# Weighting the routed rows before their scatter instead of when they are added, with half of the joining on GpSimd

**Trace summary.** How to read it: one execution, slowest core, us unless ns; L and a number is a source line. 1 busy time by engine, 2 the same in 40 slices (tenths; PEclk the granted TensorE clock), 3 DMA queues, 4 the chain that set the end, 5 groups by cost and what they waited for, 6 DMA issues and landing times.

```text
span 1418.8 us, 21057 instructions
## 1 busy us (share of the span) xinstructions
PE 1286.1 (91%) x6262; PEld 929.6 (66%) x6262; DVE 1124.3 (79%) x2503; ACT 1016.6 (72%) x2106; POOL 407.9 (29%) x408
## 2 busy tenths in 40 slices
PE   6979928899999999999999999999999999788992
PEld 5869915566666656666665665666566666577992
DVE  6967756778896987889698788969878896576774
ACT  4858813787878688787867877686887878466881
POOL 5736644311203032030303203030320300145563
PEclk8989957899999999999999999999999999789997
DMA  9789521101011020101102010210201012033883
GB/s 313 255 284 315 198 65 30 45 6 42 15 43 39 9 50 5 42 15 44 39 11 47 6 42 15 44 39 9 49 6 42 10 44 72 8 118 125 264 280 90
DMA packets 81552, 112.59 MB, mean 79 GB/s; under 512 B 24889, under 2 KB 65011, under 8 KB 73234
## 3 DMA queue, kind: packets, MB, share of 16 engines
q1 hardware_dynamic: 75936, 102.81, 24.6%
q0 software_dynamic: 5504, 8.45, 1.7%
HBM read 68.14 MB, written 26.56 MB: 67 GB/s over the span
## 4 chain that ended last, share of the span: by engine, by line
PE 65%; DVE 9%; ACT 8%; issue 7%; DMA 6%; POOL 3%; SPq 1%; POOLq 0%; DVEq 0%; ACTq 0%
PE bank L1541 7%; PE bank L1543 7%; PE bank L1542 7%; PE bank L1471 7%; PE bank L1518 6%; PE bank L1519 6%; PE bank L1444 4%; DMA sums<-raw 3%; DVE w_hi L1204 2%; POOL x_sorted L650 2%; PE bank L1449 2%; ACT w_hi L837 2%; PE bank L1353 2%; PE bank L1278 2%; PE bank L1555 2%
## 5 line engine op out<-in xcount | busy, mean ns | idle before, releaser
L1204 DVE TENSOR_TENSOR w_hi<-hbuf,w_hi 128x512 fp32r<-128x512 f32 (+3 forms) x640 | 419.9, 657 | 97.4 <-ACT w_hi L837 55.1
L835 ACT ACTIVATE hbuf<-bank 128x512 f32<-128x512 f32 (+3 forms) x640 | 343.0, 536 | 212.1 <-PE bank L1519 98.7
L837 ACT ACTIVATE w_hi<-bank 128x512 fp32r<-128x512 f32 (+3 forms) x640 | 340.1, 531 | 0.0
L1141 DVE TENSOR_REDUCE max_part<-bank 128x1 f32<-128x512 f32 x384 | 260.6, 683 | 23.6 <-PE bank L1471 20.0
L1138 DVE CUSTOM_DVE_ANT_0 bank<-bank,mask_qk 128x128 f32<-128x128 f32 (+3 forms) x256 | 125.1, 492 | 33.0 <-PE bank L1471 32.6
L694 POOL TENSOR_TENSOR k_cross_B<-qk_stage,k_rows_B 64x512 fp32r<-64x512 f32 x32 | 42.3, 1321 | 376.2 <-ACT k_rows_B L786 376.0
L1541 PE MATMUL bank<-w_hi,w_lo 128*65 128x512 f32 (+1 forms) x320 | 127.5, 398 | 20.5 <-DVE w_hi L1204 19.4
L1471 PE MATMUL bank<-w_lo,w_hi 65*128 65x512 f32 (+2 forms) x320 | 138.3, 445 | 2.5 <-DVE max_part L1141 1.6
L657 POOL DMA_INDIRECT y_parts<-xn,row_u x108 | 107.8, 998 | 98.5 <-DVE xn L970 74.0
L1518 PE MATMUL bank<-w_hi,w_lo 67*128 67x512 f32 (+1 forms) x320 | 125.1, 391 | 10.0 <-ACT w_hi L837 6.1
L694 POOL TENSOR_TENSOR xnT_lo<-qk_stage,w_lo 64x512 fp32r<-64x512 f32 x32 | 40.9, 1277 | 305.4 <-ACT qk_stage L794 305.1
(11 more groups left out here) (218 smaller groups left out, 2797.0 us busy)
## 6 DMA issues: line engine op xcount, KB each, us to landing
w_hi<-w_split SPq DMA_DIRECT2D x19, 1024.0 KB
w_lo<-w_split SPq DMA_DIRECT2D x19, 1024.0 KB
xnT<-x_sorted SPq DMA_DIRECT2D x36, 193.5 KB
w_split<-split SPq DMA_DIRECT2D x6, 1024.0 KB, 4.6
qk_stage<-in_L_ffn_W SPq DMA_DIRECT2D x16, 256.0 KB, 6.2
qk_stage<-y_parts SPq DMA_DIRECT2D x16, 256.0 KB, 4.7
xnT_lo<-w_lo SPq DMA_DIRECT2D x8, 512.0 KB, 4.9
xnT_hi<-w_hi SPq DMA_DIRECT2D x8, 512.0 KB, 6.6
```

The costliest lines, as they stand in the source:

```text
L835: act.activation(prob[:, n % 2, 0:width], bank[n % 2][:, 0:width], ACT.Exp, scale=SCALE)
L837: act.activation(prob_hi[:, n % 4, 0:width], bank[n % 2][:, 0:width], ACT.Exp, scale=SCALE)\
L1141: dve.reduce_max(max_part[:, i, part:part + 1], src, axis=AX.X).then_inc(mx_read, 1)
L1204: dve.tensor_tensor(prob_lo[:, n % 2, 0:width], prob[:, n % 2, 0:width], prob_hi[:, n % 4, 0:width].bitcast(F32), ALU.subtract).then_inc(p ...
```

**Old kernel.**

- time, median of 3 runs: 1420.29 us (1417.73 to 1420.73)
- profiled execution: its time, its span: 1420.73 us, 1418.8 us
- PE busy: 1286.1 us, 91% of the span
- VectorE (DVE) busy: 1124.3 us, 79%
- ScalarE (ACT) busy: 1016.6 us, 72%
- GpSimd (POOL) busy: 407.9 us, 29%
- chain that ended last: PE 65%, DVE 9%, ACT 8%, issue 7%, DMA 6%, POOL 3%

**Task.**

```python
x = x + 0.5 * ffn(layernorm(x), ...)
x = x + attn(layernorm(x), w_kv_down, w_kv_up, w_q, w_out)
x = x + 0.5 * ffn(layernorm(x), ...)

def ffn(xf, ...):                       # 8 experts, 2 of them per token, 2 shared ones
    sh = gelu(einsum('td,sdh->sth', xf, sW1) + sb1[:, None, :])
    shared = (einsum('sth,shd->std', sh, sW2) + sb2[:, None, :]).mean(axis=0)
    gates = xf @ rW + rb
    topk_vals, topk_idx = top_k(gates, 2)
    topk_probs = softmax(topk_vals)     # the two shares of a token
    w = sum(topk_probs[:, :, None] * onehot(topk_idx), axis=1)
    h = gelu(einsum('td,edh->eth', xf, W1) + b1[:, None, :])
    y = einsum('eth,ehd->etd', h, W2) + b2[:, None, :]
    return shared + einsum('te,etd->td', w, y)
```

**Modification.** A sorted row gets one more column, which holds the share of its token for that choice. The shares are therefore computed before the first unit's split and before the scatter of x, instead of six units before the end. For each routed unit VectorE copies the shares of its rows aside (four buffers), and where it copied the turned output out of PSUM it now multiplies it by them, so that `y_parts` holds weighted rows. What is loaded back is then only added: in groups 0 and 1 VectorE adds both choices to the residual, 512 columns at a time; in groups 2 and 3 GpSimd adds the two choices to each other and VectorE adds the sum.

```diff
--- before.py
+++ after.py
@@ -92,10 +92,11 @@
     SHARED = S * GROUPS
     ROUTED = (TOP * T - E) // UNIT + E
     NU = SHARED + ROUTED
-    ROW = P + 1
+    ROW = P + 2
+
+    JOINED = 2
     NO_TOKEN = 1 << 20
     SLOTS = 4
-    SHARE_AT = NU - 6
     RAW = 4
     FILLS = 6
     FILL = ROUTED * UT * ROW // FILLS
@@ -182,7 +183,6 @@
         bn = sb("bn", [P, TILES, 6])
         mean_var = sb("mean_var", [P, TILES, 2])
         gate = sb("gate", [P, 7, TILES, E])
-        share = sb("share", [P, TOP, TILES])
         rev = sb("rev", [P, E])
         minus_half = sb("minus_half", [P, TILES])
         euler = sb("euler", [P, TILES])
@@ -264,6 +264,9 @@
             return w_all[:, RAW + e % RAW, :].rearrange("p (h d) -> p h d", d=P)
 
         XS = 3
+
+        SHARES = 4
+        row_share = [stat[:, 1 + i // 2, i % 2 * 4:i % 2 * 4 + UT] for i in range(SHARES)]
         xs = [xnT[:, i * UT * ROW:(i + 1) * UT * ROW].rearrange("p (a c) -> p a c", c=ROW) for i in range(XS)]
         y_tok = [xn[:, i * UT:(i + 1) * UT, :] for i in range(Y_RING)]
         y_back = w_all
@@ -309,7 +312,8 @@
         y_summed = sem("y_summed")
         h_split, weighted, ffn_mm, ffn_added = sem("h_split"), sem("weighted"), sem("ffn_mm"), sem("ffn_added")
         gate_mm, gap_ready, gap_exp = sem("gate_mm"), sem("gap_ready"), sem("gap_exp")
-        share_ready = sem("share_ready")
+        parts_joined = sem("parts_joined")
+        share_ready, share_taken = sem("share_ready"), sem("share_taken")
         b1_mm, b1T_ready = sem("b1_mm"), sem("b1T_ready")
         bn_done = sem("bn_done")
         rows_split = sem("rows_split")
@@ -589,7 +593,7 @@
             for i in range(ROUTED):
                 pool.memset(unit_no[:, i:i + 1], float(i)).then_inc(pool_step, 1)
             for k in range(TOP):
-                pool.iota(x_rows[:, :, k, P:ROW].rearrange("p a o -> p (a o)").bitcast(U32), pattern=[[P, TILES]],
+                pool.iota(x_rows[:, :, k, P:P + 1].rearrange("p a o -> p (a o)").bitcast(U32), pattern=[[P, TILES]],
                           base=k * T, channel_multiplier=1).then_inc(pool_step, 1)
 
             def row_surroundings_A():
@@ -640,6 +644,7 @@
                 pool.tensor_tensor(lo, w2_raw(e), hi.bitcast(F32), ALU.subtract).then_inc(w2_lo_ready, 1)
 
             def scatter_x(f):
+                pool.wait_ge(share_ready, f + 1)
                 for k in range(TOP):
                     pool.wait_ge(placed, 3 * f + 1 + k)
                     if k == 0 and f == 0:
@@ -657,6 +662,12 @@
                     pool.indirect_dma_start(y_parts, bass.IndirectOffsetOnAxis(row_u[:, i, a:a + 1], 0),
                                             y_tok[i % Y_RING][:, a, :], None, bounds_check=TOP * T - 1, oob_is_err=False)\
                         .then_inc(y_scattered[i % Y_RING], 16)
+
+            def join_parts(f):
+                for g in range(JOINED, GROUPS):
+                    pool.wait_ge(y_back_loaded[g], 32 * (f + 1))
+                    pool.tensor_tensor(y_back[:, TOP * g, :], y_back[:, TOP * g, :], y_back[:, TOP * g + 1, :], ALU.add)\
+                        .then_inc(parts_joined, 1)
 
             rstd(0, 0)
             lo_w1(0)
@@ -668,11 +679,12 @@
             lo_w1(1)
             round_w2(1)
             lo_w2(1)
+            second_choice(0)
             scatter_x(0)
-            second_choice(0)
             for i in range(ROUTED):
                 scatter_y(0, i)
             row_surroundings_A()
+            join_parts(0)
             for g in range(GROUPS):
                 rstd(1, g)
             pool.wait_ge(ffn_added, GROUPS)
@@ -718,10 +730,11 @@
             pair_body(PAIRS - 1, last=True)
             for g in range(GROUPS):
                 rstd(2, g)
+            second_choice(1)
             scatter_x(1)
-            second_choice(1)
             for i in range(ROUTED):
                 scatter_y(1, i)
+            join_parts(1)
 
 
         @block.scalar
@@ -906,15 +919,16 @@
 
             def add_routed(f, g):
                 if g == 0:
-                    dve.wait_ge(share_ready, f + 1)
                     dve.wait_ge(ffn_added, GROUPS * f + GROUPS)
                 dve.wait_ge(y_back_loaded[g], 32 * (f + 1))
+                part = resid_flat[:, g * BANK:(g + 1) * BANK]
+                if g >= JOINED:
+                    dve.wait_ge(parts_joined, (GROUPS - JOINED) * f + g - JOINED + 1)
+                    dve.tensor_tensor(part, y_back[:, TOP * g, :], part, ALU.add).then_inc(y_summed, TOP)
+                    dve.wait_ge(y_summed, (GROUPS * f + g + 1) * TOP)
+                    return
                 for k in range(TOP):
-                    for t in range(g * GQ, g * GQ + GQ):
-                        ins = dve.scalar_tensor_tensor(
-                            out=resid[:, t, :], in0=y_back[:, TOP * g + k, (t - g * GQ) * P:(t - g * GQ + 1) * P],
-                            scalar=share[:, k, t:t + 1], in1=resid[:, t, :], op0=ALU.mult, op1=ALU.add)
-                    ins.then_inc(y_summed, 1)
+                    dve.tensor_tensor(part, y_back[:, TOP * g + k, :], part, ALU.add).then_inc(y_summed, 1)
                     dve.wait_ge(y_summed, (GROUPS * f + g) * TOP + k + 1)
 
             def ffn(f):
@@ -930,6 +944,7 @@
                     dve.tensor_copy(b1T, bank[5][:, 0:ALL * HT].rearrange("p (e h) -> p e h", h=HT)).then_inc(b1T_ready, 1)
                 choices(f)
                 first_places(f)
+                shares(f)
                 for u in range(NU):
                     n = f * NU + u
                     dve.wait_ge(y_mm, n - 2 + 1 + CR_Y)
@@ -942,8 +957,6 @@
                                           h_hi[u % 2][:, ht, wide].bitcast(F32), ALU.subtract).then_inc(h_split, 1)
                     if u == 0:
                         other_places(f)
-                    if u == SHARE_AT:
-                        shares(f)
                     if 1 <= u != SHARED:
                         take_output(f, u - 1)
                     for g in RETURN_AT.get(u, []):
@@ -967,8 +980,10 @@
                 dve.wait_ge(y_tok_mm, n + 1)
                 if i >= Y_RING:
                     dve.wait_ge(y_scattered[i % Y_RING], scatters_of(f, i - Y_RING))
-                dve.tensor_copy(y_tok[i % Y_RING].rearrange("p a c -> p (a c)"), bank[5][:, 0:UNIT])\
-                   .then_inc(y_tok_copied, 1)
+                dve.wait_ge(share_taken, n + 1)
+                dve.tensor_tensor(y_tok[i % Y_RING], bank[5][:, 0:UNIT].rearrange("p (a c) -> p a c", c=P),
+                                  row_share[i % SHARES].rearrange("p (a o) -> p a o", o=1).broadcast_to([P, UT, P]),
+                                  ALU.mult).then_inc(y_tok_copied, 1)
 
             def split_rows_of(f, i):
                 m = f * ROUTED + i
@@ -980,9 +995,13 @@
                     dve.wait_ge(y_scattered[i], scatters_of(0, ROUTED - 1 - (ROUTED - 1 - i) % Y_RING))
                 dve.wait_ge(xs_loaded[i % XS], 16 * (sum(j % XS == i % XS for j in range(ROUTED)) * f + i // XS + 1))
                 dve.scalar_tensor_tensor(out=row_u[:, i, :],
-                                         in0=xs[i % XS][:, :, P:ROW].rearrange("p a o -> p (a o)").bitcast(U32),
+                                         in0=xs[i % XS][:, :, P:P + 1].rearrange("p a o -> p (a o)").bitcast(U32),
                                          scalar=float(NO_TOKEN), in1=unfilled[:, i * UT:(i + 1) * UT],
                                          op0=ALU.min, op1=ALU.max)
+                if i >= SHARES:
+                    dve.wait_ge(y_tok_copied, m - SHARES + 1)
+                dve.tensor_copy(row_share[i % SHARES], xs[i % XS][:, :, P + 1:ROW].rearrange("p a o -> p (a o)"))\
+                   .then_inc(share_taken, 1)
                 dve.tensor_tensor(xnT_lo[:, cols], bank[4][:, 0:UNIT], xnT_hi[:, cols].bitcast(F32), ALU.subtract)\
                    .then_inc(xs_split, 1)
 
@@ -1035,8 +1054,9 @@
                 ex = stat[:, 4, :]
                 link(dve.tensor_scalar(stat[:, 3, :], ex, 1.0, None, ALU.add))
                 link(dve.reciprocal(stat[:, 5, :], stat[:, 3, :]))
-                link(dve.tensor_scalar(share[:, 0, :], stat[:, 5, :], 0.5, None, ALU.mult))
-                dve.tensor_tensor(share[:, 1, :], ex, share[:, 0, :], ALU.mult).then_inc(share_ready, 1)
+                share = [x_rows[:, :, k, P + 1:ROW].rearrange("p a o -> p (a o)") for k in range(TOP)]
+                link(dve.tensor_scalar(share[0], stat[:, 5, :], 0.5, None, ALU.mult))
+                dve.tensor_tensor(share[1], ex, share[0], ALU.mult).then_inc(share_ready, 1)
 
             n_units, first, first_row, last, end_row = (by_expert[:, i, :] for i in range(5))
             n_tokens = bank[5][:, P:P + E]
```

**Effect.** The edit hardly moved the run time (+0.43%).

The changed kernel took 1426.07 us (median of 4 runs, 1425.2 to 1427.69) against 1419.01 us for the kernel before (4 runs, 1417.33 to 1420.73): a ratio of 1.0043, interval 1.0028 to 1.0058. It is slower, by 7.1 us between the medians and 6.1 us by the ratio. Single executions of one kernel spread over more than 10 us here, so medians and stretches within a trace are compared, not two spans.

What follows compares the result with a forecast made beforehand. It took the chain from VectorE's first places to GpSimd's row scatters to bound routing and TensorE the routed units. Its terms, +1.6 +0.4 -1.3 -1.9, sum to -1.2 us; it expected 1419.3 us, within 1415.5 to 1423.5.

Steps and rivals of the forecast that it cites:

- its sum of -1.2 us: Whole kernel: +1.6 at routing, +0.4 in routed units, -1.3 on the way into attention, -1.9 at the end.
- The step that failed: Kernel's end: with transfers landing until about 1412, group 3's join and addition end near 1414, about 1.9 us earlier.
- The second step: Into attention: GpSimd's joins precede the first rstd; group 0 comes no earlier, group 1 about 1.3 us earlier.
- The third: Routing start: four small VectorE operations delay scatter and first split, +1.6 us in all; routed units add +0.4 us.
- +0.4 for the units: Routed units: a three-column copy each, output copy becomes a multiplication; TensorE sets the pace, so +0.4 us.
- GpSimd's power of 2.9 us for the shares: Routing start: 2.94 us moved ahead of the first scatter, into GpSimd's idle time, ending before the first places.
- The strongest way to the other side: Slowed GpSimd joins delay rstd and last store, later scatter delays row loads: 1424.5 us; slower by over 0.2%: 0.23.

**Why the prediction was wrong.**

The forecast was 1419.3 us, a gain of about 1 us (its sum of -1.2 us, taken from 1420.29, gives 1419.1); the kernel took 1426.07 us against 1419.01. The main cause is that joins were given to GpSimd at all: with every addition left on VectorE and the rest of the change kept, the kernel took 1419.16 us, with the joins beside it on the same chip 1426.81 us. In the traces of those two, 4.5 of the 7.7 us between them lie behind the last addition, where every engine waits for GpSimd's closing drain.

The step that failed is the end. The prediction's sum stopped at the last addition and took 1.9 us off there, as if the span ended a fixed time behind it. The additions did come sooner: from the first load back to the end of the last addition it is 13.33 us before and 11.93 after, a gain of 1.4. What was left out is that GpSimd closes its part of the program with a drain, a closing instruction that ends 7.8 us behind its last work and for which all engines wait. Before, it ran from the end of the last scatter at 1401.5 to 1409.3, out of sight. With a join as GpSimd's last instruction, ended at 1415.0, it ends at 1422.85, and SyncE, through at 1418.3, waits 4.7 us for it; before, that wait was 0.2 us. This was shown in the kernel before, with none of the change in it: a memset of 0.10 us on GpSimd after the last addition made it take 1425.11 us, and a bare wait of GpSimd for the last addition, with no instruction behind it, 1425.95 us, against 1420.07 us. With the joins of the second feed-forward alone put back on VectorE the changed kernel took 1419.7 us. It stood in the trace of the kernel before, in the sequencers' instructions of the closing line: GpSimd's drain from 1397.5 for 11.763 us, 4 us of them the last scatters.

The second step is the joins of the first feed-forward. The prediction saw that they stand ahead of rstd, but let the normalised group 0 come no later and counted 1.3 us of gain at group 1, for which TensorE waits. From the first load back to TensorE's transposes of group 0 it is 12.51 us before, 14.24 with the joins and 10.36 without them; to those of group 1 it is 17.23 us before (186.74 to 203.97), 17.33 with the joins and 14.18 without them (186.26 to 200.44). So there was no gain at group 1, and 3 us were to be had: GpSimd comes to rstd only after the last load has landed and both joins are done, and VectorE waits for that. With these joins alone put back on VectorE the kernel took 1421.99 us (ratio 1.0013 to the kernel before, against 1.0043 with them), some 4 us less, known to within 3; of the 3.15 us of lead in the traces without and with any joins, 2.04 were left at the second loads back.

The third is a term that was too small: the routing, put at +1.6 us for both feed-forwards together, for the shares' small operations ahead of the row scatter, and +0.4 for the units. That GpSimd's power of 2.9 us for the shares would be hidden, and that the small operations would cost some 0.8 us in a feed-forward, held: from the last rstd to the first scatter it is 14.03 us before and 14.75 after. But the second feed-forward as a whole, from that rstd to the first load back, took 161.7 to 161.9 us in three traces of kernels without the change and 163.8 to 165.8 in five with it, about 3 us more where 1.0 was counted. The shares are 0.7 of it. The rest lies in the scatters (from the first of them to the first unit's load of rows 44.0 us in the three, 44.2 to 46.8 in the five) and in the units (from there to the first load back 103.8 to 104.0 and 104.1 to 106.1), in parts that differ from trace to trace; what causes it was not isolated and stays open. For the first feed-forward the same loss can't be told: the first load back was issued between 184.2 and 186.7 us without the change and between 185.8 and 187.0 with it.

Counted by these stretches in the kernels' traces: about 0 for the way into attention, some 3 us lost in the second feed-forward, 1.4 gained in the last additions and 4.5 lost behind them, about 6 us, against 6.1 by the ratio and 7.1 between the medians. The change without joins comes out level (ratio 0.9992, interval 0.9980 to 1.0004): in its trace the quicker additions save 3.1 us into attention and 1.7 at the end, and the second feed-forward's routing takes 3.4 back.

The strongest way to the other side that the prediction named was joins, slowed beside a busy VectorE, that hold up rstd and the last store, with a later scatter behind them, at 1424.5 us. It was right that rstd is held up, but by joins of 1.26 us each that were not slowed, and the later scatter is a part of the 3 us lost in the second feed-forward. The last addition came no later, though the very last join took 1.55 us; and of the 4.5 us behind it this way says nothing. That its time lies near the measured one is in good part luck.

**What to carry to other kernels.**

An engine that is idle near the end is not free: look up when each engine closes its part of the program, in the sequencers' instructions of the last line, before giving it late work. An estimate from the rows of the changed kernel: SyncE was through at 1418.3, so GpSimd's last instruction would have had to end by about 1418.3 - 7.85, or 1410.5, to cost nothing there; its last join ended at 1415.0, 4.5 us later. Before, GpSimd finished 17 us before the end, and the 0.69 us of VectorE time that a join saves were not worth giving that up. And work given to an engine that runs in program order is paid by everything that stands behind it there: with a join that waits for the last load ahead of the first group's rstd, the first group waits for the last load too.

**What the runs showed of the hardware.**

GpSimd's closing drain took 7.82 us although the engine had been idle for 15 us before it, 7.95 us begun with a memset of 0.10 us, and 7.8 to 7.9 us counted from the end of a join or a scatter. The other engines' drains had no such time: those of VectorE and SyncE took 17 and 13 ns, and those of TensorE (0.6 us) and ScalarE (2.4 us), issued while the engine's last instructions ran, ended within 0.1 us of them (in the kernel before at 1395.4 and 1390.3, the last instructions at 1395.35 and 1390.27). The Trainium skill, "VectorE: DVE Perf Modes", section "The DRAIN you can't avoid", tells of drains that the runtime puts in, from the preamble and postamble, as about 12 ns on all five engines. The drains here stand on the kernel's own closing line, and no run shows that they are of that kind; the 13 and 17 ns are near that figure, GpSimd's 7.8 us are not. Whether the length comes from the indirect transfers that GpSimd issued in this kernel was not tried.

A join of 128x512 on GpSimd took 1.26 us alone and 1.55 to 1.67 us in the last joins of three traces, which ran beside an addition on VectorE (1413.45 and 1413.20 in the changed kernel). In the three the two overlapped for 0.44 to 0.55 us and the join took 0.29 to 0.41 us longer; the addition took 0.69 us as elsewhere.
